# An LSTM with a routed expert layer behind it: x1 of a unit of 16 steps is transposed at position 14 of the unit itself, in place of position 1 of the unit that follows

## What was changed

`turn_x1` of a tile now runs at position 14 of the very unit whose tokens it holds (`turn_x1(sub)`), in all 32 units, and no longer at position 1 of the unit after. What goes with it:

- ACT's copy into `acc` moves to position 14 too, and waits for the store of tile `sub - 2`, which had the same half of `acc`;
- POOL gathers `xt` at position 0 of the unit itself. It now does so in unit 0 as well, and no longer in the tail;
- the waits that guard `rx_ps` change: the transposes wait for the logits of the tile before and for the last share of the next unit, `route` waits for one more copy (`acc_init` at `m + 2`), and the second share of a unit waits for the logits' read in place of the copy.

```diff
+TURN_AT = 14
 def share_term(sub, n):
                         if c == 1 and sub > 1:
-                            pe.wait_ge(acc_init, sub)
+                            pe.wait_ge(gate_step, GATE_STEPS * (sub - 2) + 1)
 def route(m, par):
-                pe.wait_ge(acc_init, m + 1)
+                pe.wait_ge(acc_init, m + 2)
 def turn_x1(m):
                 pe.wait_ge(xt_done, m + 1)
-                pe.wait_ge(gate_step, GATE_STEPS * m + 1)
+                if m > 0:
+                    pe.wait_ge(gate_step, GATE_STEPS * (m - 1) + 1)
+                if m < SUBS - 1:
+                    pe.wait_ge(share_done, GC * m + GC + 2)
 side of TensorE
-                if routing and i == 1:
-                    turn_x1(m)
+                if i == TURN_AT and sub < SUBS:
+                    turn_x1(sub)
 side of ScalarE
-                if routing and i == 1:
-                    act.wait_ge(xt_full, m + 1)
-                    act.wait_ge(out_sent[par], 16 * (u - 1 + par) + 16)
-                    act.copy(acc[:, par, :], rx_ps[:, 0:D]).then_inc(acc_init, 1)
+                if i == TURN_AT and sub < SUBS:
+                    act.wait_ge(xt_full, sub + 1)
+                    act.wait_ge(out_sent[1 - par], 16 * u + 16)
+                    act.copy(acc[:, 1 - par, :], rx_ps[:, 0:D]).then_inc(acc_init, 1)
 jobs of GpSimd
-                if routing and i == 0:
-                    if not (isinstance(m, int) and m == 0):
-                        when(xt_full, m)
-                    pool.tensor_copy(xt[:, :, :, :], x_of(m)).then_inc(xt_done, 1)
+                if i == 0:
+                    if sub > 0:
+                        when(xt_full, sub)
+                    pool.tensor_copy(xt[:, :, :, :], x_of(sub)).then_inc(xt_done, 1)
 end of GpSimd's list
-            jobs(SUBS, 0, 0, True, False)
```

## What the kernel has to compute

```python
# cond2: an LSTM over t = 0..511, started from cond_1024, its gates fed by x1
a = x1_t @ Wx + b + prev_h @ Wh
next_c = sigmoid(a_f) * prev_c + sigmoid(a_i) * tanh(a_g)
next_h = sigmoid(a_o) * tanh(next_c)
# ffn: each token's hidden state goes to the one expert (of 8) with the highest probability
logits = hs @ router_w + router_b
gate = max(softmax(logits)); e = argmax(logits)
out = x1 + gate * (hs @ expert_w[e] + expert_b[e])
```

## Where the time went without the edit

| | |
|---|---|
| median of three runs | 2722.06 us (2721.38 to 2722.85) |
| the profiled execution's own time | 2720.89 us |
| its span in the trace | 2718.8 us |
| recurrence: first to last `tc` (L1441) | 1703.16 to 2705.62 us, 512 steps |
| last expert matmul starts / last store is issued | 2714.17 / 2716.16 us |
| PE busy in the span | 2628.0 us, 97% |

### Its profile

The page is one execution under the profiler, slowest core; times in us unless marked ns, Lnnn a source line. Parts: engine busy times, 40 slices in busy tenths (PEclk is TensorE's granted clock), DMA queues, the critical chain, the costliest instruction groups (busy, mean ns, idle before and its releaser), DMA issues. The chain is left out here.

```text
span 2718.8 us, 95528 instructions
## 1 busy us (share of the span) xinstructions
PE 2628.0 (97%) x37206; PEld 2259.8 (83%) x37206; DVE 1855.5 (68%) x6089; ACT 1390.6 (51%) x4726; POOL 669.2 (25%) x1011
## 2 busy tenths in 40 slices
PE   4899999979999999999999998999999999999999
PEld 3688888858888888888888887888888888888887
DVE  7666667746667666666666666576666677666676
ACT  2455555545555555555555555444444444444443
POOL 3022224432222222222222222222222222222220
PEclk7899999989999999999999999999999999999999
DMA  4334434425554555465545554000000000000000
GB/s 133 126 131 132 135 124 147 144 77 192 179 179 154 194 185 177 152 198 177 174 161 193 173 170 156 15 8 10 8 8 8 8 8 10 8 8 8 8 8 11
DMA packets 130782, 278.54 MB, mean 102 GB/s; under 512 B 18118, under 2 KB 47046, under 8 KB 124328
## 3 DMA queue, kind: packets, MB, share of 16 engines
q1 hardware_dynamic: 123848, 252.66, 28.6%
q0 software_dynamic: 3584, 14.70, 1.4%
q10 hardware_dynamic: 3008, 6.39, 0.7%
HBM read 175.12 MB, written 98.57 MB: 101 GB/s over the span
## 5 line engine op out<-in xcount | busy, mean ns | idle before, releaser
L970 POOL TENSOR_TENSOR prob<-prob,rinv 128x512 f32<-128x512 f32 x256 | 259.7, 1041 | 829.4 <-DVE rinv L1016 827.7
L1429 ACT ACTIVATE forget<-f_ps 128x16 f32<-128x16 f32 x512 | 93.8, 183 | 392.4 <-PE f_ps L1253 392.4
L906 ACT ACTIVATE prob<-prob,nmax 128x512 f32<-128x512 f32 x256 | 184.4, 721 | 164.2 <-DVE nmax L1008 164.2
L1023 DVE COPY dist<-dist_ps 128x320 f32<-128x320 f32 x256 | 124.9, 488 | 121.3 <-PE dist_ps L726 121.3
L1474 POOL TENSOR_TENSOR now<-share,now 128x128 f16<-128x128 f32 x248 | 106.0, 427 | 365.4 <-DVE hs L1609 216.1
L1253 PE MATMUL f_ps<-hs,whh 128*128 128x32 f16 x4096 | 180.1, 176 | 0.0
L1253 PE MATMUL o_ps<-hs,whh 128*128 128x32 f16 x4096 | 179.8, 176 | 0.0
L1253 PE MATMUL g_ps<-hs,whh 128*128 128x32 f16 x4096 | 179.8, 176 | 0.0
L1584 DVE SCALAR_TENSOR_TENSOR acc<-ffn_ps,pick,acc 128x128 f32<-128x128 f32 x512 | 173.9, 342 | 1.9 <-PE ffn_ps L1336 1.6
L459 DVE TENSOR_TENSOR h_lo<-gelu,h_hi 128x512 fp32r<-128x512 f32 x192 | 139.7, 767 | 49.1 <-ACT h_hi L322 48.8
L1336 PE MATMUL ffn_ps<-weh,hs 128*128 128x512 f16 x512 | 171.9, 379 | 0.0
(11 more groups left out here) (243 smaller groups left out, 8548.2 us busy)
## 6 DMA issues: line engine op xcount, KB each, us to landing
skew<-dist SPq DMA_DIRECT2D x256, 320.0 KB, 2.7
prob<-skew SPq DMA_DIRECT2D x256, 256.0 KB, 2.9
raw<-in_w_dram SPq DMA_DIRECT2D x48, 1024.0 KB, 5.5
part<-context SPq DMA_DIRECT2D x34, 1024.0 KB, 5.2
context<-split POOLq DMA_DIRECT2D x8, 1024.0 KB, 5.1
x_raw<-in_xT_dram SPq DMA_DIRECT2D x8, 512.0 KB, 6.2
x<-in_xT_dram ACTq DMA_DIRECT2D x4, 1024.0 KB, 9.5
raw_w<-in_wqkvo_dram SPq DMA_DIRECT2D x4, 1024.0 KB, 6.7
```

The source lines that it names most:

```text
L906: act.activation(prob[:, i, :], prob[:, i, :], ACT.Exp, scale=-1.0, bias=nmax[:, i:i + 1], accum_out=total[:, i:i + 1]).then_inc(exp_done, 1)
L970: pool.tensor_tensor(prob[:, i, :], prob[:, i, :], rinv[:, i:i + 1].to_broadcast([P, L]), ALU.mult).then_inc(prob_done, 1)
L1023: dve.tensor_copy(dist[:, q, HALF_WIN:WIN], dist_ps[1][:, 0:HALF_WIN]).then_inc(dist_right, 1)
```

## Expected

PE was taken to bound position 1, the loop through ACT and DVE the other steps; -8.7 - 0.06 - 0.46 + 1.9 - 0.44 = -7.8 us from 2722.06 gave 2714.3 us, range 2711.9 to 2717.5.

## On the chip

New time over old: 0.9967, so close to no change.

The changed kernel takes 2713.55 us in the median of 20 runs, against 2722.09 us of the kernel before in 20 runs. The two medians are 8.5 us apart; the ratio is 0.9967 with a 95% interval of 0.996 to 0.9975, which is 9.0 us less, between 6.8 and 10.9. The forecast was 2714.3, 7.8 us less. Some executions of most kernels here are about 9 us longer than the others of the same kernel, and in the two traces that there are of such an execution (the second one of the kernel before, and experiment 6) the recurrence begins at 1713 to 1714 us in place of 1703 to 1706 and is no longer than in the others. For that reason the parts are compared inside the recurrence, from the first to the last tanh of the cell, and not by spans or ratios alone.

What follows compares the result with a forecast made beforehand.

Steps and rivals of the forecast that it cites:

- The bound: PE bounds position 1, 2.23 us a step; elsewhere the loop through ACT and DVE, 1.94; removing the transposes gains 8.7 us.
- the late gathering of unit 7: Within the 8.7 us at position 1: PE's waits for a late `xt`, 0.8 us in total, go too.
- The price of position 14: Transposes there stick out 0.06 us over the idle time in units 1 to 31, +1.9 us in all.
- I take 0.06, the measured one: Cost at position 14 taken from the last unit's position 1, 2.00 us against 1.94; bounds 0.04 and 0.29.
- the forecast case: Main case, chance 0.67: 0.06 to 0.08 us a unit at position 14, gains of 5.4 to 8.9 us.
- The clock: Low clock early in unit 1: 1.2 us more gained if it stays up, 0.7 lost if the stretch comes later.
- I take neither: Neither the 1.2 us gain nor the 0.7 us loss from a clock shift in unit 1 entered the sum.
- The rival with the clock staying up: Clock stays up in unit 1 as work lands where PE lacked it: gain 9.0 us, 2713.1 us; chance 0.12.
- The prediction's own sign of being wrong: Position 14 over 2.05 us, a wait for `acc_init`, `out_sent` or `share_done`, or unit 1's low clock moving or growing.
- What was put at nothing: At positions 14 and 0: ACT's copy, its wait for the store, `route`'s new wait and POOL's gathering, each 0 us.
- The waits on PE: Added waits at the transposes, `route` and the second share: 0 us, as a bound +1.2 us for the transposes' wait.
- The tail: After the last unit, the gate's sigmoids no longer wait behind the copy: -0.44 us, bounds 0.3 and 0.46.

Runs made afterwards that it cites:

- experiment 6: Changed kernel with transposes at position 15 and two unread fp16 matmuls at each of positions 13 to 15 of unit 0: ratio 0.9965 to the kernel before, median 2713.2 us.
- experiment 1: Kernel before, with GpSimd gathering `xt` at position 13 of the unit itself: ratio 1.0027 to the kernel before, recurrence 1005.30 us.
- experiment 2: Changed kernel with the two transposes at position 14 done twice, the first pair unread: span 2718.3 us, recurrence 1000.45 us, one execution.

## Review

### Why the prediction was right, and where it missed

- **The bound.** PE at position 1, the loop through the engines elsewhere: shown. Without the transposes position 1 takes 1.94. 8.7 forecast, 8.6 measured, the late gathering of unit 7 included.
- **The price of position 14.** The mechanism was right, the size was not: 0.06 a unit was forecast and 0.026 measured, 1.1 us over the kernel. The step that failed is "I take 0.06, the measured one". The row it rests on, the last unit's position 1, had the same PE work but also an `xt` that came in at the last moment; experiment 1 took that away and the row became 1.97. A wait so short that the profile names no releaser for it was in the row. The range of 0.06 to 0.08 for the forecast case and the lower bound of 0.04 were set too high for the same reason. That a second pair would cost 0.22 (experiment 2) shows that the idle time was read rightly.
- **The clock.** "I take neither" missed 1.2 us. The rival with the clock staying up, given 0.12, is the one that came about in both executions of the changed kernel, at its price of 1.2 in the first pair and about 0.7 in the second. The prediction's own sign of being wrong, that the low clock of unit 1 moves, came with it: it is gone from unit 1, and once a short one stands in unit 0. The reason given for the rival, work ahead of the gap, is not shown: transposes added there alone changed nothing. The Trainium skill ("TensorE: Matmul & The Clock Gate", Part 4: PE-mode transpose) says that transposes don't count towards the activity that releases the clock. The three executions with added transposes agree, with 2.37 or 2.38 and then 2.8 to 3.1 in spite of them. In the changed kernel the outcome is the one that the prediction had tied to the rule not holding, and the runs do not show why.
- **What was put at nothing.** ScalarE's copy: shown, four of them are hidden. The waits on PE, the store, `route`: inside the recurrence of the trace after, no engine is idle for `acc_init`, `out_sent` or `share_done` at these places. GpSimd's gathering at position 0: no cost there, but experiment 1 shows that this depends on the place to within some 0.1 us, which the forecast had not looked at.
- **The tail.** 0.44 forecast, 0.46 measured.

Two errors of the same sign, 1.1 and 1.2, make the difference between the 7.8 forecast and the 10.0 measured in the recurrence and the tail. The runs show 9.0 with 6.8 to 10.9. So the gain of the traced pair lies beyond the forecast's own range of 5.4 to 8.9; that the median of 2713.55 is within 0.8 us of the forecast is closer than its terms deserved.

### What to carry to other kernels

Where a chain around all engines sets the step, write down for each position how much PE work fits in before the step grows, and move work from the position that is over to one that is under; the price is what sticks out, and a step elsewhere with the same work gives it, if what that step waits for is also the same. A moved operand should be ready well before its use: a producer that ends just in time costs a few hundredths of a microsecond that no list of waits shows. And the engine that prepares it has a place of its own to be chosen, as a copy of GpSimd over VectorE's scan, which is in the loop, cost 0.14 us a time.

### What was not expected of the hardware

- The scan of 128x32 elements on VectorE took 0.38 us in place of 0.23 beside a GpSimd copy of 128x256; a product of 128x16 with one input in PSUM kept its 0.17 beside the same copy.
- Two fp32 transposes of 128x128 held up the matmul behind them by 0.25 to 0.26 us with operands long ready, by 0.27 with operands just ready, and by 0.46 at a granted clock of 0.50.
- A stretch of 1.2 GHz came at almost the same place of unit 1 in seven of seven traces of kernels that had transposes there, and was absent or half as long in five of five that had not.
